# Late query blocks split over the first two chunk steps, with their buffers moved out of the gather buffer

### Which function is being tuned?

```python
def hgt_layer(x, ntype, src, dst, etype, Wk, Wq, Wv, Wa, pri, Watt, Wmsg, skip):
    k, q, v = typed_linear(x, ntype, Wk), typed_linear(x, ntype, Wq), typed_linear(x, ntype, Wv)
    k_e, q_e, v_e = (k[src], q[dst], v[src])
    ...
    a = jnp.sum(kw * q_e, axis=-1) * pri.T[etype] / SQRT_D
    amax = jax.ops.segment_max(a, dst, num_segments=n)
    ea = jnp.exp(a - amax[dst])
    esum = jax.ops.segment_sum(ea, dst, num_segments=n)
    msg = (mv * (ea / esum[dst])[:, :, None]).reshape(-1, H * HD)
    h = jax.ops.segment_sum(msg, dst, num_segments=n)
    alpha = jax.nn.sigmoid(skip)[ntype][:, None]
    return typed_linear(h, ntype, Wa) * alpha + x * (1.0 - alpha)
```

### What was edited?

The 25 blocks are made in three parts. VectorE makes 13 blocks (FIRST) at the head of the first step, three more (up to BEFORE = 16) between that step's four products, five operations after each of the first three, and the other nine in the second step: three operations at each of 13 places in the statistics of chunk 0, and what is left after them, ahead of the messages of chunk 0. TensorE and ScalarE make 16 blocks in the first step and spread nine over the second. For those nine VectorE also does the first scaling that ScalarE did. The buffers move from kv[2] to msg and to the odd onehot buffer, which holds a copy of wq as well. Chunk 2's gathers now wait for that copy only. SyncE's query loads of chunk 1 wait for 16 stored blocks, those of chunk 2 for all 25. The messages of chunk 0 and the odd onehots wait until the late blocks are out of their buffers.

```diff
@@ -52,6 +53,7 @@
...
 QB = 0
+FIRST, BEFORE = 13, 16
 NODES_FIRST = TE * CT // NB
...
@@ -851,13 +853,19 @@
...
-        spare = kv[2][:, :, :].rearrange("p j f -> p (j f)")
-        late_rows = [spare[:, (3 + 2 * i) * D:(5 + 2 * i) * D].rearrange("p (i f) -> p i f", i=2) for i in range(2)]
-        late_masked = [spare[:, 7 * D + i * NT * NB:7 * D + (i + 1) * NT * NB].rearrange("p (t n) -> p t n", t=NT) for i in range(4)]
+        in_msg = msg[:, :, :].rearrange("p j f -> p (j f)")
+        in_onehot = onehot[1][:, :, :].rearrange("p j f -> p (j f)")
+        late_wq = in_onehot[:, 0:NT * D].rearrange("p (t n) -> p t n", t=NT)
+        late_rows = [in_onehot[:, (NT + 2 * i) * D:(NT + 2 * i + 2) * D].rearrange("p (i f) -> p i f", i=2) for i in range(2)]
+        pieces = [in_msg[:, k * NB:(k + 1) * NB] for k in range(8)] + [in_onehot[:, (NT + 4) * D + k * NB:(NT + 4) * D + (k + 1) * NB] for k in range(4)]
+        late_masked = [pieces[i * NT:(i + 1) * NT] for i in range(4)]
         late = list(range(QB, NBLK))
...
             return l * len(late) + (b - QB)
+
+        def scaled_before(b):
+            return l * (3 * NBLK - BEFORE) + (2 * b if b <= BEFORE else 3 * b - BEFORE)
...
@@ -897,8 +905,8 @@
...
                     sp.dma_start(pl[p][:, :], places[bass.ds(ch.c * CT, CT), :].rearrange("(a t) e -> a (t e)", a=1).to_broadcast([P, CT * TE])).then_inc(s["places_in"][p], 16)
-                    if not ch.before(2):
-                        done = late_before(NBLK if ch.before(1) else NODES_FIRST)
+                    if not ch.before(3):
+                        done = late_before(NBLK if ch.before(2) else BEFORE if ch.before(1) else NODES_FIRST)
                         for i in range(2):
...
@@ -926,9 +934,7 @@
...
                     if isinstance(ch.turn, int) and ch.c == 2:
-                        pool.wait_ge(s["late_scaled"], late_before(NBLK) * (NT - 1))
-                        for i in range(2):
-                            pool.wait_ge(s["late_out"][i], 16 * ((late_before(NBLK) + 1 - (i + QB) % 2) // 2))
+                        pool.wait_ge(s["late_wq"], l + 1)
                     pool.nop(nofuse=True)
...
@@ -949,7 +955,7 @@
...
                     act.wait_ge(s["late_masked"], (n + 1) * NT)
-                    a.activation(x_t[:, b * NB:(b + 1) * NB], late_masked[n % 4][:, 0, :], ACT.Copy, scale=rest[:, 0:1]).then_inc(s["late_first"], 1)
+                    a.activation(x_t[:, b * NB:(b + 1) * NB], late_masked[n % 4][0], ACT.Copy, scale=rest[:, 0:1]).then_inc(s["late_first"], 1)
...
@@ -966,6 +972,10 @@
...
                     rel = edge_ix[:, bass.ds(ch.c, 1), CT:2 * CT].rearrange("p a k -> p (a k)").bitcast(F32)
+                    if q == 0 and ch.before(1) and not ch.before(2):
+                        act.wait_ge(s["late_scaled"], (l + 1) * (3 * NBLK - BEFORE))
+                        for i in range(2):
+                            act.wait_ge(s["late_out"][i], 16 * ((late_before(NBLK) + 1 - i) // 2))
                     wait(act, s["onehot"], ch.quarters(q) - 2)
...
@@ -1004,38 +1014,55 @@
...
                             index(Chunk(l, 0, k))
-                        late_scale(late[0])
-                        for b in late:
-                            if b + 1 < NBLK:
+                        a.activation(late_wq, wq, ACT.Copy).then_inc(s["late_wq"], 1)
+                        late_scale(0)
+                        for b in range(BEFORE):
+                            if b + 1 < BEFORE:
                                 late_scale(b + 1)
                             late_out(b)
-                            if b == 12:
+                            if b == NODES_FIRST:
                                 build_spread(ch, 0, True)
...
                         query_out(ch, 1, True)
+                    second = ch is not None and ch.before(1) and not ch.before(2)
+                    behind = iter(range(BEFORE, NBLK) if second else ())
+
+                    def late_outs(count):
+                        for b in itertools.islice(behind, count):
+                            late_out(b)
+
                     if ch:
...
                         build(older, 3)
+                    late_outs(1)
                     if ch:
                         query_out(ch, 2, False)
+                        late_outs(1)
                         build_spread(ch, 3, False)
+                    late_outs(1)
                     if prev:
...
                         a.activation(wave["ea"][:, :], wave["shift"][:, :], ACT.Exp).then_inc(s["act_steps"], 1)
+                    late_outs(1)
                     if ch:
                         query_out(ch, 3, False)
+                    late_outs(1)
                     if prev:
                         build(prev, 0)
+                    late_outs(1)
                     if nxt:
                         build_spread(nxt, 0, False)
+                        late_outs(1)
                         build_spread(nxt, 1, False)
+                    late_outs(1)
                     if nxt and ch and ch.before(1) and not (isinstance(nxt.turn, int) and nxt.c == NCH - 1):
...
                         build(prev, 1)
+                    late_outs(1)
                     if nxt:
...
@@ -1120,41 +1147,58 @@
...
                         for t in range(NT):
-                            last = t_.matmul(ag_ps[n % 2][:, i * D:(i + 1) * D], late_masked[n % 4][:, t, i * P:(i + 1) * P], wq[:, t, :], start=(t == 0), stop=(t == NT - 1))
+                            last = t_.matmul(ag_ps[n % 2][:, i * D:(i + 1) * D], late_masked[n % 4][t][:, i * P:(i + 1) * P], late_wq[:, t, :], start=(t == 0), stop=(t == NT - 1))
                     last.then_inc(s["late_mm"], 1)
...
                     if first:
-                        for b in late:
+                        pe.wait_ge(s["late_wq"], l + 1)
+                        for b in range(BEFORE):
                             late_query(b)
...
                             turn_keys(ch, q, True)
+                    second = ch is not None and ch.before(1) and not ch.before(2)
+                    behind = iter(range(BEFORE, NBLK) if second else ())
+
+                    def late_queries(count):
+                        for b in itertools.islice(behind, count):
+                            late_query(b)
+
                     if prev:
                         to_rows(prev, 0, "max_edges")
+                    late_queries(1)
                     if ch:
...
                         turn_keys(ch, 2, False)
+                    late_queries(1)
                     if prev:
                         to_cols(prev, 0, "max_right")
+                    late_queries(1)
                     if ch:
...
                         sum_heads(ch, 1)
+                        late_queries(1)
                         spread_queries(ch, 3, False)
                         turn_keys(ch, 3, False)
+                    late_queries(1)
                     if older:
...
                         to_rows(prev, 1, "sum_edges")
+                    late_queries(1)
                     if older:
...
                         sum_heads(ch, 2)
+                    late_queries(1)
                     if prev:
                         to_cols(prev, 1, "sum_right")
+                    late_queries(1)
                     if ch:
                         sum_heads(ch, 3)
+                    late_queries(1)
                     if nxt:
...
@@ -1183,26 +1227,39 @@
...
                     wait(dve, s["late_mm"], n - 3)
-                    wait(dve, s["late_scaled"], (n - 3) * (NT - 1))
+                    wait(dve, s["late_scaled"], scaled_before(b - 3) if b >= 4 else l * (3 * NBLK - BEFORE))
                     for t in range(NT):
-                        v.scalar_tensor_tensor(late_masked[n % 4][:, t, :], ntype_b[:, b * NB:(b + 1) * NB], float(t), x_t[:, b * NB:(b + 1) * NB],
-                                               ALU.is_equal, ALU.mult).then_inc(s["late_masked"], 1)
+                        yield v.scalar_tensor_tensor(late_masked[n % 4][t], ntype_b[:, b * NB:(b + 1) * NB], float(t), x_t[:, b * NB:(b + 1) * NB],
+                                                     ALU.is_equal, ALU.mult).then_inc(s["late_masked"], 1)
...
                     x_b = x_t[:, b * NB:(b + 1) * NB]
-                    dve.wait_ge(s["late_first"], n + 1)
+                    if b < BEFORE:
+                        dve.wait_ge(s["late_first"], l * BEFORE + b + 1)
+                    else:
+                        dve.wait_ge(s["late_masked"], (n + 1) * NT)
+                        yield v.tensor_scalar(x_b, late_masked[n % 4][0], rest[:, 0:1], None, ALU.mult).then_inc(s["late_scaled"], 1)
                     for t in range(1, NT):
-                        if t > 1:
-                            dve.wait_ge(s["late_scaled"], n * (NT - 1) + t - 1)
```

(45 more changed lines are left out.)

### What did one profiled run look like?

How to read it: one execution, slowest core, us unless ns; L and a number is a source line. 1 busy time by engine, 2 the same in 40 slices (tenths; PEclk the granted TensorE clock), 3 DMA queues, 4 the chain that set the end, 5 groups by cost and what they waited for, 6 DMA issues and landing times. The chain is left out here.

```text
span 4548.4 us, 126198 instructions
## 1 busy us (share of the span) xinstructions
PE 3727.5 (82%) x28306; PEld 3364.9 (74%) x28306; DVE 3517.7 (77%) x12402; ACT 3193.5 (70%) x7526; POOL 3120.1 (69%) x3300
## 2 busy tenths in 40 slices
PE   8887887888877878888898888887888887888887
PEld 6777777777777777777677777777777777777777
DVE  6787777777777777877777777777777777777786
ACT  4577777777777777777436777777777777777774
POOL 0477777777777777777205777777777777777773
PEclk9999999999999999999799999999999998999998
DMA  8866666666666676666367666666666666666662
GB/s 316 270 198 197 188 201 194 192 199 194 193 197 191 199 200 196 191 196 196 110 264 220 195 196 197 191 195 199 192 193 198 193 192 195 190 198 195 190 199 65
DMA packets 742417, 895.61 MB, mean 197 GB/s; under 512 B 120562, under 2 KB 597808, under 8 KB 741553
## 3 DMA queue, kind: packets, MB, share of 16 engines
q0 software_dynamic: 154752, 422.78, 32.7%
q1 hardware_dynamic: 571409, 457.20, 32.4%
q10 hardware_dynamic: 15392, 6.66, 0.5%
HBM read 794.81 MB, written 91.36 MB: 195 GB/s over the span
## 5 line engine op out<-in xcount | busy, mean ns | idle before, releaser
L940 POOL DMA_INDIRECT kv<-kv_table,edge_ix x3224 | 3066.2, 951 | 1064.4 <-issue 913.9
L1106 PE MATMUL bank<-edge_onehot,edge_msg 128*128 128x128 f32 x6448 | 954.8, 302 | 196.8 <-DVE edge_msg L1226 192.9
L1238 DVE TENSOR_TENSOR acc<-acc,bank 128x128 f32 x3224 | 917.6, 285 | 203.8 <-PE bank L1111 71.4
L1106 PEld LDWEIGHTS bank<-edge_onehot,edge_msg 128*128 128x128 f32 x6448 | 856.6, 211 | 225.4 <-issue 116.2
L972 ACT ACTIVATE edge_dist<-ramp,edge_ix 128x128 bf16<-128x128 f32 x3232 | 1020.9, 388 | 0.0
L1063 PE MATMUL bank<-edge_spread,edge_qw 128*128 128x128 f32 x6448 | 916.4, 288 | 7.9 <-ACT edge_spread L986 6.5
L998 ACT ACTIVATE edge_qe<-bank 128x512 f32<-128x512 f32 x808 | 475.7, 589 | 607.0 <-PE bank L1063 599.7
L1089 PE MATMUL bank<-edge_prod,head_sum 128*128 128x128 f32 x6448 | 901.4, 290 | 0.3
L1063 PEld LDWEIGHTS bank<-edge_spread,edge_qw 128*128 128x128 f32 x6448 | 828.3, 201 | 26.9 <-ACT edge_spread L986 7.4
L1089 PEld LDWEIGHTS bank<-edge_prod,head_sum 128*128 128x128 f32 x6448 | 806.7, 200 | 18.0 <-DVE edge_prod L1215 0.3
L1077 PE MATMUL bank<-ident,kv 128*128 128x128 f32 x3224 | 519.2, 286 | 230.9 <-DMA kv<-kv_table,edge_ix 229.6
(11 more groups left out here) (145 smaller groups left out, 3446.2 us busy)
## 6 DMA issues: line engine op xcount, KB each, us to landing
edge_qw<-queries SPq DMA_DIRECT2D x3232, 64.0 KB
edge_pl<-places SPq DMA_DIRECT2D x202, 512.0 KB
kv_table<-kv SPq DMA_DIRECT2D x100, 768.0 KB, 4.2
kv<-kv_table,edge_ix POOLq DMA_INDIRECT x3224
edge_em<-edge_masks SPq DMA_DIRECT2D x202, 192.5 KB
queries<-kv ACTq DMA_DIRECT2D x50, 128.0 KB
edge_tm<-tile_masks SPq DMA_DIRECT2D x202, 4.0 KB
acc<-in_x SPq DMA_DIRECT2D x6, 512.0 KB, 6.3
```

Source lines behind the costliest of these rows:

```text
L940: pool.indirect_dma_start(kv[ch.tri][:, j, :], None, table[:, :], bass.IndirectOffsetOnAxis(ap=ix[ch.tri][:, j:j + 1], axis=0)).then_inc(s ...
L1106: last = t_.matmul(ag_ps[q % 2][:, k * TE:(k + 1) * TE], msg[:, q * QT + k, :], onehot[ch.par][:, q * QT + k, :], start=True, stop=True)
L1238: v.tensor_tensor(acc[:, bass.ds(at[j], TE)], acc[:, bass.ds(at[j], TE)], ag_ps[q % 2][:, k * TE:(k + 1) * TE], ALU.add).then_inc(s["added ...
```

### How fast was the old version?

| what | value |
|---|---|
| median of 3 runs | 4552.72 us |
| the profiled execution's own time | 4550.12 us |
| its span in the profile | 4548.4 us |
| busy: PE, DVE, ACT, POOL | 3727.5, 3517.7, 3193.5, 3120.1 us |
| POOL idle before gathers, put down to "issue" | 913.9 us in 2999 stops of at most 0.3 us |
| layer 0: first gather, chunk 2's first, chunk 3's first | 160.00, 207.31, 233.62 us |
| layer 1: the same three | 2402.68, 2453.24, 2477.54 us |
| layer 0: DVE's work on the 25 query blocks | 155.5 to 203.7 us |
| layer 0: DVE's first, third and fourth product of chunk 0 start | 205.79, 211.22, 214.13 us |
| layer 0: DVE's first message of chunk 0 starts | 232.18 us |

### What happened to the run time?

New time over old: 1.0047, so close to no change.

The changed kernel took 4574.26 us, the median of 6 runs (4568.85 to 4577.74), against 4552.08 us for the kernel before on the same chips. The ratio is 1.0047 with a 95% interval of 1.0037 to 1.0058: 22 us slower. The profiled execution has a span of 4575.3 us (4548.4 before).

What follows compares the result with a forecast made beforehand. GpSimd's gathers were taken to set the pace, 20 us a chunk; chunk 3's first gather, some 5 us later in each of two layers, gave 4553 + 11 = 4564 us. Predicted: 4563 us, range 4543 to 4580.

Steps and rivals of the forecast that it cites:

- The chain: Second step: last mask about 224 us, matmuls and copy 2 to 3, store to load 2.5, loads 4, queries 3, weights 1.
- Gathers set the pace, so the time moves by how far chunk 3's first gather moves.: GpSimd, each layer: a gather takes 1.25 us with issue, 20 us a chunk; chunk 3's first gather waits for chunk 0's messages.
- The free gathers of chunk 2 bring nothing by themselves.: GpSimd: removing chunk 2's stops, 5.9 us in layer 0 and 8.8 in layer 1, only lengthens chunk 3's wait.
- The first scan comes at about 199 us.: VectorE, layer 0: the statistics' first scan comes at about 199 us in place of 216.2, 17 us earlier.
- 45 late operations behind the scan take 18 us, for about 34 us in all.: VectorE, scan to first message: 18 us of late operations join 16 us, few idle gaps filled; near even, 233 us.
- The queries of chunk 2 stand ahead of the weights on TensorE; messages start near 238 us, chunk 3's gather at about 239 and 5 us later than before.: TensorE, layer 0: chunk 2's queries need all 25 blocks stored, moving chunk 3's gather from 233.6 to about 239 us.
- And likewise in layer 1.: Layer 1: chunk 3's first gather comes some 5 us later, as in layer 0.

### Why was the prediction right in direction and low in size?

The prediction was 4563 us (4543 to 4580), slower by 11 us; the kernel took 4574.26 us, slower by 22 (ratio 1.0047, 1.0037 to 1.0058).

The main cause of the outcome: chunk 2's query loads now wait until all 25 query blocks are stored, the last nine of them are made inside the statistics of chunk 0, and TensorE's program has chunk 2's queries ahead of chunk 0's weights. So the messages of chunk 0, and with them the gathers of chunk 3, wait for a store and a load. With only this wait lowered from 25 to 16 blocks the kernel took 4552.75 us, a ratio of 1.0000 (0.9991 to 1.0010) to the kernel before. With all 25 blocks back in the first step, and the buffers still moved, it took 4556.25 us. The range of the prediction holds the measured time, but the loss was twice the 11 us forecast. The chain was forecast rightly; its size in layer 1 and a loss behind chunk 4 were not.

- "Gathers set the pace, so the time moves by how far chunk 3's first gather moves." Right for the larger part. The spans of the two profiled executions differ by 26.9 us (4548.4 and 4575.3), more than the medians' 22; of these, 14.9 are this gather's, which moved by 4.7 us in layer 0 and 10.1 in layer 1, counted from each layer's first gather.
- "The free gathers of chunk 2 bring nothing by themselves." Right: with the buffers moved and no late block in the second step, chunk 3 started after 73.8 and 74.5 us, where it was 73.6 and 74.9 before.
- "The first scan comes at about 199 us." It came at 200.53, 15.6 us earlier than before in place of 17. VectorE waited 6.49 us for the first product, since ScalarE had 16 stores to make ahead of it.
- "45 late operations behind the scan take 18 us, for about 34 us in all." VectorE ended them 28.1 us behind the scan and was busy for 26.1 of these: they filled the waits inside the statistics better than was thought. It had no say in the end: VectorE then idled for 9.09 us.
- "The queries of chunk 2 stand ahead of the weights on TensorE; messages start near 238 us, chunk 3's gather at about 239 and 5 us later than before." Measured 237.73 and 239.17 us, 4.7 us later. The parts were each off by little: from the last mask to the store 4.0 us (2 to 3 said), store to load 2.5 (2.5), to the queries on TensorE 3.5 (4), from there to the message 5.3 (4). They add up to some 3 us more than said, and the last mask came at 222.40 us, 1.6 earlier than said: that the end came out so near is in part luck.
- "And likewise in layer 1." This is the term that was mis-sized: 10.1 us, not 5. In layer 1 the first product came 34.1 us after the first gather, 4.1 us later than in layer 0. The prediction had no term for ScalarE's waits for a stored row to land before its buffer could be used again: over the first 16 blocks they were 9.0 us in layer 1, the last of them 3.90, and 6.0 in layer 0. From there the lag grew: the last store came 5.8 us later than in layer 0 and the message 6.6. Before the change the messages of the two layers, counted in the same way, differed by 1.2 us. How much of this comes back in other executions is open: in the kernel whose loads for chunk 2 waited for 16 blocks only, which has the same first step, layer 1's first product came 1.8 us later than layer 0's, and in the one where only TensorE's order was changed 0.2 us earlier.
- Not in the prediction at all: 9.0 of the 26.9 us lie behind chunk 4's start. From there to the last gather of the layer both layers together took 3883.7 us before and 3892.7 in the changed kernel. In the four kernels that changed its weights' order, its split or its loads it was 3.9 to 7.9 us longer than before, and 1.5 in the kernel before with TensorE's order alone changed; each is one execution. Most of it is small stops of GpSimd that the messages end: 7.3 us beyond the usual 0.30 us of issue in eight stops, against 1.0 in two before. In all seven kernels they stand ahead of a chunk whose number is 6k + 5, and its buffer is freed in the first of the six steps that make up a turn of the loop. At the head of every turn but a layer's first, 30 in all, VectorE stood for 3.4 to 7.7 us with nothing that the profile shows to wait for. Timeline of the changed kernel, VectorE's first scan in such a step, and the longest of the eight stops behind it:

```profile
4089.77 0.42 DVE L1332 TENSOR_TENSOR_SCAN edge_fwd<-edge_em,bank 128x128 f32<-128x128 bf16 x1 [7.12 <-issue]
...
4108.73 0.94 POOL L946 DMA_INDIRECT kv<-kv_table,edge_ix  x1 [1.95 <-DVE edge_msg L1283]
```

The kernel before has these standstills too, and their length varies from turn to turn. With chunk 2's loads early there were 9.4 us of such stops and yet no loss in the median, with chunk 3 starting 2.0 and 2.2 us earlier than before; with no late block 3.4, and in the kernel before with TensorE's order changed, whose buffers were not moved, 3.1. So part of the 9.0 us may be scatter between executions. What makes VectorE stand there, and whether the change adds to it, was not tested and stays open. The last 3 us lie before the first gather, between the layers, behind the last gather and between chunks 3 and 4.

### What carries over to other kernels?

When part of a stage is postponed into the next one, look for who waits for the *whole* stage: here one load's wait for all 25 blocks turned work that filled idle slots into a chain of last mask, store, load and matmul of 15 us. A release given to an engine that waits for something else a step later buys nothing; find its next wait first. And in an engine with a fixed program order, an item that waits for memory holds everything behind it, so moving one victim ahead of it saves that one and leaves the next: with chunk 0's weights put ahead of chunk 2's queries the kernel took 4562.65 us, and 11.6 of the 22 us were saved.

### What did the runs show of the hardware?

From the issue of the last block's store to HBM to the issue of the first load that waits for it, 2.50 to 2.54 us passed in eight of twelve places: 226.41 to 228.93 and 2484.75 to 2487.28 in the changed kernel, 227.41 to 229.93 with six late blocks, 204.67 to 207.18 before, and four more. In the other four it was 3.25 to 3.91 us, as in layer 1 of the kernel before (2449.32 to 2453.12). The Trainium skill, page "DMA: Bandwidth & Descriptors", section "Anatomy of one DMA — SWDGE (gpsimd) path", puts a fixed cost of about 2.0 us on a DMA, most of it the receipt for the last write; these stores go out from ScalarE's queue and not GpSimd's, and the 2.5 us of the eight, which also hold SyncE's start of the load, are near it. A store can take longer: with the DMA engines 92% busy (2439.9 to 2446.0 us) ScalarE's wait for a row buffer reached 3.90 us.

The wait also cost TensorE its clock. Stretches of the changed kernel, layer 0: TensorE idle ahead of chunk 2's queries, their first quarter, and from there to the weights; a row has the stretch, its length, each engine's busy us (instructions), the granted clock as a share of full speed, the DMA share and GB/s:

```profile
224.90:232.40 7.50, 0.05 (x1) 0.00 (x0) 3.53 (x10) 1.45 (x4) 0.16 (x1) 0.80 0.33 96
232.40:234.50 2.10, 2.04 (x9) 2.07 (x10) 0.00 (x0) 0.00 (x0) 0.00 (x0) 0.50 0.43 123
234.50:237.30 2.80, 2.80 (x19) 2.63 (x17) 0.00 (x0) 2.72 (x7) 0.00 (x0) 0.69 0.34 99
```

After 7.5 us of idling the granted clock was 0.50, the 1.2 GHz level, and the same eight instructions took 2.05 us that took 1.06 us at a granted clock of 1.00 in the kernel whose loads for chunk 2 waited for 16 blocks only, where TensorE had not stopped. From the first queries to the weights it was 4.55 us (232.46 to 237.01) against 2.66 (226.31 to 228.97), with TensorE busy throughout in both: the idle time itself made its chain 1.9 us longer. The Trainium skill, page "TensorE: Matmul & The Clock Gate", section "Part 1: The HAM clock gate (the "warmup" mystery)", says that an idle TensorE falls back to 1.2 GHz; the trace agrees.
